# A second tile table, a shorter lead and a lighter router on a graph layer with eight experts

## The chip, the cores and the metric

The kernel runs on one NeuronCore of one Trainium2 chip. The metric is the device time of one execution in microseconds; the kernel before takes 863.07 us, the median of three runs (862.66 to 867.12).

## The reference, cut to what matters

`x` is 64 x 128 x 256 in float32, so 8192 tokens of 256 features; `adj` is 128 x 128. There are two layers, each added to its input after a normalisation over the features:

```python
def gnn(x, adj, weight, bias):
    deg_inv_sqrt = where(adj.sum(1) > 0, rsqrt(adj.sum(1)), 0)
    norm_adj = adj * deg_inv_sqrt[:, None] * deg_inv_sqrt[None, :]
    return einsum('nm,bmo->bno', norm_adj, x @ weight) + bias
def ffn(x, Wg, bg, W1, W3, W2):               # 8 experts, hidden width 512
    top_vals, top_idx = top_k(x @ Wg + bg, 2) # two experts for each token
    gate = softmax(top_vals)                  # spread over the experts
    for each expert: y += gate[expert] * ((silu(x @ W1) * (x @ W3)) @ W2)
x = x + gnn(layernorm(x)); x = x + ffn(layernorm(x))
```

## The kernel before, in words

The work has two parts. **Part one** runs over 16 groups of 512 tokens (`NG` = 16, four blocks of 128, `G` = 4), in numbered steps 0 to 16. A group's step loads its rows (`xg`), takes their statistics on VectorE (`statistics1`), normalises on ScalarE (`normalise1`), multiplies with the adjacency and the weight on TensorE (`z`, `gnn`), adds the residual on VectorE (`residual`, counted by `h1_done`), stores it, and normalises again (`normalise2`, `high_parts` on ScalarE, `low_parts` on POOL: each value is kept as the sum of two float16). A step later the group is finished: TensorE turns the rows and multiplies with the router (`finish`), VectorE chooses the two experts of each token (`route`), TensorE counts how many earlier tokens chose the same expert (`picks_before`), VectorE makes slots out of that (`places`), and POOL scatters the rows to each expert's region in DRAM, eight indirect DMAs per group (`scatter`).

**Part two** runs over 71 tiles of 256 scattered rows (`NT` = 71). A tile's rows are loaded and turned by a DMA (`load_tile`, on SP's queue), TensorE makes four blocks of two products (48 matmuls, L1356), ScalarE and VectorE make the hidden rows of them (`silu` L610, `hid` L1077, the high part L600, the low part L1063), TensorE multiplies the tile before down (24 matmuls, L1328, in `down`), VectorE scales the result (`scale_y` L1100) and POOL adds it to the output with two indirect DMAs (`add`, L534). Each add waits until the add before has landed; VectorE's `take_target` (L1057) waits for the add two tiles back.

**The lead.** The expert weights have to be prepared first. In steps 1 to 4 their squares are made, two experts a step: ScalarE squares two of the three pieces of each expert (L673), VectorE the third (L1126), and TensorE sums them (`sum_squares`). In step 4 the sum gives one scale (`scales`). In steps 4, 5, 6 and 7 the weights of two experts a step are cut into a high and a low float16 half: ScalarE makes the high halves (`cut_weights`, six pieces a step, L686), VectorE five low halves (`low_weights`, L971), POOL the sixth (L510 and L515). The halves of an expert are written over the float32 weights of the expert before, so a piece waits for the low half of that one. `LEAD` = 7 is the last step without tiles.

**The tables.** Which tile takes which expert's rows depends on the counts. VectorE builds a table (`early_table`) behind step 7 out of the first `ROUTED` = 6 groups: it can promise `EARLY` = 17 full tiles. Steps 8 to 14 each do a group and two tiles, 14 tiles (`INTERLEAVED`). Step 15 ("last") has a group and no tile, step 16 ("end") finishes group 15. Tile 14 follows, then the table of the rest (`late_table`, then `located` behind tile 15), which needs all 16 groups. SP stores eight blocks of padding rows behind the ends of the regions (L435) as soon as the counts are known, and then waits for padding, all scatters and the table before it loads tile 17.

The order on each engine is written out by hand: each engine has its own program of steps, in order, and all waits are on semaphores. SP's and POOL's DMAs go through their own queues in the order of issue.

Of the kernel before, what the change touches and what calls it, by code (L numbers as in the profile page):

```python
# [41 lines left out]
def build(nc, x, adj, gnn_w, gnn_b, wg, bg, w1, w3, w2, out):  # L42
# [26 lines left out]
    LEAD = 7  # L69
    ROUTED = LEAD - 1  # L70

    EARLY = ROUTED * PER_GROUP - (E - 1)
    PER_STEP = 2
    SQUARES, CUTS = 4, 4
    PAIR = 2
    FIRST_CUT = SQUARES
    assert HC * D == PIECE and PAIR * SQUARES == E and PAIR * CUTS == E and FIRST_CUT + CUTS == LEAD + 1
    INTERLEAVED = PER_STEP * (NG - 2 - LEAD)
    assert (NG - LEAD) % 2 == 1 and INTERLEAVED < EARLY and (NT - EARLY) % 2 == 0

# [4 lines left out]

    DVE_LINKS = {"cut": 36, "tiles": 36}
# [10 lines left out]
    with ExitStack() as ctx:  # L97
# [60 lines left out]
        mean_var = sb("mean_var", [P, 2, G, 2], F32)  # L158
        std = sb("std", [P, 2, G], F32)
# [18 lines left out]
        full = sb("full", [P, E], F32)  # L178
# [83 lines left out]
        picks_ready = sem("picks_ready")  # L262
        before_ready = sem("before_ready")
        places_ready = sem("places_ready")
        squares_act = sem("squares_act")
        squares_dve = sem("squares_dve")
# [33 lines left out]
        def phase1_steps(engine, step, between, steps=None):  # L300

            def pairs(n0, n1, kind):

                base = steps.at + steps.done if steps is not None else 0
                with engine.Fori(0, (n1 - n0) // 2) as i:  # L310
                    for k in range(2):
                        if steps is not None:
                            steps.restart(i * (2 * DVE_LINKS[kind]) + (base + k * DVE_LINKS[kind]))
                        step(i * 2 + (n0 + k), (n0 + k) % 2, kind)
                        assert steps is None or steps.done == DVE_LINKS[kind], (kind, steps.done)
                if steps is not None:
                    steps.restart(base + (n1 - n0) * DVE_LINKS[kind])

# [3 lines left out]
            pairs(FIRST_CUT + 1, LEAD, "cut")  # L322
            step(LEAD, LEAD % 2, "cut")
            between()
            step(LEAD + 1, (LEAD + 1) % 2, "tiles")
            step(LEAD + 2, (LEAD + 2) % 2, "tiles")
            pairs(LEAD + 3, NG - 2, "tiles")
            step(NG - 2, (NG - 2) % 2, "tiles")
            step(NG - 1, (NG - 1) % 2, "last")
            step(NG, NG % 2, "end")  # L330

        def early(n, par, k):
# [116 lines left out]
        def _(pool):  # L449
# [88 lines left out]
            def step(n, par, kind):  # L538
# [24 lines left out]
                if kind in ("scales", "cut"):  # L563
                    low_weights(n)
# [900 lines left out]
```

## Time and profile before

| | us |
|---|---|
| median of three runs | 863.07 |
| the profiled execution | 864.95 |
| its span in the profile | 863.2 |
| TensorE busy (matmul) | 750.2, 87% |
| VectorE busy | 561.3, 65% |
| ScalarE busy | 420.1, 49% |
| POOL busy | 421.1, 49% |

The numbers of the profile belong to one execution, which is not that of the median. Times in the rows count from the start of its span. PE is TensorE, DVE VectorE, ACT ScalarE. The time in brackets behind a row is how long the engine stood idle before it and what ended that. Several instructions of one line that follow each other are one row with their count.

### The profile page before, as it was taken

The numbers are of one execution on the slowest core, as the hardware profiler recorded it, in microseconds if no ns is written. First come the engines' busy times: TensorE is split into PE (matmuls) and PEld (weight loads), VectorE is DVE, ScalarE is ACT, GpSimd is POOL, SyncE is SP. The second block draws the span as 40 slices with busy tenths as digits, with TensorE's granted clock in tenths as the row PEclk, the third lists the DMA queues.
The fourth block names the chain that finished last, engine by engine and source line by source line (L and its number), as shares of the span: only waits on it lengthen the run. The fifth ranks groups of instructions, "written<-read, shape, count | busy, mean of one in ns | idle before, by whom it ended". The sixth has DMA issues, their size and how long they took to land. (4 is left out here: it accounts for less than half of the span.)

```text
span 863.2 us, 23445 instructions
## 1 busy us (share of the span) xinstructions
PE 750.2 (87%) x6460; PEld 636.5 (74%) x6461; DVE 561.3 (65%) x2041; ACT 420.1 (49%) x1010; POOL 421.1 (49%) x365
## 2 busy tenths in 40 slices
PE   4688456689999999859699999999999999999992
PEld 3455344467777878748588888888888888888881
DVE  5667798876778777745565655665565556655651
ACT  3657676446566676632334434443444344434431
POOL 2247677537655666666334334433443344334433
PEclk9889676689999999969799999999999999999997
DMA  6983333346355564526454445445544444455433
GB/s 235 331 289 116 99 100 99 99 117 159 91 115 118 128 146 106 93 71 196 66 72 68 55 74 74 67 57 73 74 64 59 74 74 61 62 74 74 61 50 37
DMA packets 149662, 88.08 MB, mean 102 GB/s; under 512 B 100209, under 2 KB 141298, under 8 KB 149618
## 3 DMA queue, kind: packets, MB, share of 16 engines
q1 hardware_dynamic: 122866, 51.08, 25.0%
q0 software_dynamic: 26752, 36.46, 23.3%
q8 instruction: 22, 0.36, 0.2%
q14 instruction: 22, 0.18, 0.1%
HBM read 21.89 MB, written 47.00 MB: 80 GB/s over the span
## 5 line engine op out<-in xcount | busy, mean ns | idle before, releaser
L1356 PE MATMUL bank<-xt,weights 128*128 128x256 f16 x3408 | 391.5, 275 | 8.7 <-DMA xt<-routed 8.2
L1356 PEld LDWEIGHTS bank<-xt,weights 128*128 x3408 | 335.4, 99 | 51.7 <-issue 9.3
L534 POOL DMA_INDIRECT out_dram<-y,target x142 | 222.6, 1568 | 302.8 <-DVE y L1100 260.3
L610 ACT ACTIVATE silu<-bank,silu_scale 128x256 f32<-128x256 f32 x284 | 134.1, 472 | 220.3 <-PE bank L1356 203.2
L1328 PE MATMUL bank<-weights,shared 128*128 x1704 | 197.8, 273 | 0.8 <-DVE shared L1063 0.3
L1328 PEld LDWEIGHTS bank<-weights,shared 128*128 128x128 f16 x1704 | 165.8, 98 | 22.6 <-issue 3.1
L600 ACT CAST shared<-shared 128x256 f16<-128x256 f32 x284 | 113.5, 400 | 93.8 <-DVE shared L1077 93.8
L499 POOL DMA_INDIRECT routed<-rows,slot_index x128 | 130.6, 1020 | 58.2 <-issue 58.2
L1077 DVE SCALAR_TENSOR_TENSOR shared<-bank,up_scale,silu 128x256 f32<-128x256 f32 x284 | 131.7, 481 | 37.4 <-ACT silu L610 34.6
L1063 DVE TENSOR_TENSOR shared<-shared 128x256 f16<-128x256 f32 x284 | 121.6, 428 | 15.5 <-ACT shared L600 1.9
L1057 DVE CAST target<-staged 128x2 uint32<-128x2 int32 x71 | 12.1, 170 | 146.0 <-DMA out_dram<-y,target 146.0
L1240 PE MATMUL bank<-gw_sb,zt 128*128 128x256 f32 x256 | 85.3, 463 | 0.0
L488 POOL TENSOR_TENSOR rows<-xn,rows 128x256 f16<-128x256 f32 x64 | 51.0, 952 | 69.8 <-ACT rows L660 69.6
L1100 DVE TENSOR_SCALAR y<-bank,gate 128x256 f32<-128x256 f32 x142 | 62.1, 479 | 5.4 <-PE bank L1328 5.4
L1240 PEld LDWEIGHTS bank<-gw_sb,zt 128*128 128x128 f32 x256 | 50.5, 219 | 14.5 <-issue 3.3
L1223 PE MATMUL bank<-adj_t,xn 128*128 128x128 f32 x256 | 43.2, 309 | 3.5 <-ACT xn L592 3.5
L1238 PE MATMUL bank<-bias,ones 3*128 3x256 bf16 x64 | 19.3, 302 | 30.9 <-ACT zt L631 25.3
L845 DVE TENSOR_TENSOR h<-bank,xg 128x256 f32<-128x256 f32 x64 | 26.5, 420 | 29.6 <-PE bank L1240 29.6
L1223 PEld LDWEIGHTS bank<-adj_t,xn 128*128 128x128 f32 x256 | 41.1, 221 | 6.2 <-issue 3.6
L1238 PEld LDWEIGHTS bank<-bias,ones 3*128 3x128 bf16 x64 | 5.9, 92 | 45.0 <-ACT zt L631 25.7
L631 ACT COPY zt<-bank 128x256 f32<-128x256 f32 x64 | 22.7, 367 | 31.4 <-PE bank L1223 31.1
L649 ACT ACTIVATE xn<-h,shift,inv_std 128x256 f32<-128x256 f32 x64 | 35.0, 591 | 5.0 <-DVE shift L835 5.0
(143 smaller groups left out, 564.3 us busy)
## 6 DMA issues: line engine op xcount, KB each, us to landing
weights<-in_L_ffn_W_dram SPq DMA_DIRECT2D x24, 512.0 KB, 7.8
xg<-in_x_dram SPq DMA_DIRECT2D x16, 512.0 KB, 5.2
out_dram<-h SPq DMA_DIRECT2D x16, 512.0 KB, 3.5
out_dram<-y,target POOLq DMA_INDIRECT x142
routed<-pad_rows SPq DMA_DIRECT2D x8, 264.0 KB
routed<-rows,slot_index POOLq DMA_INDIRECT x128
xt<-routed SPq DMA_TRANSPOSE x71, 3.8
xr<-routed SPq DMA_DIRECT2D x71, 8.0 KB
```

Of the source, the lines that this page charges most:

```text
L488: nc.gpsimd.tensor_tensor(rows16[:, par, t, D:2 * D], xn2[:, par, t, :], rows16[:, par, t, 0:D], ALU.subtract).then_inc(low_ready, 1)
L499: pool.indirect_dma_start(routed, bass.IndirectOffsetOnAxis(ap=slot_index[:, par, k, t:t + 1], axis=0), rows[:, par, t, :], None).then_inc ...
L534: pool.indirect_dma_start(out, bass.IndirectOffsetOnAxis(ap=target[:, par, c:c + 1], axis=0), y[:, par, c, :], None, compute_op=ALU.add).t ...
L600: nc.scalar.copy(hh[:, par, 0, hc, :], hid[:, hc, :]).then_inc(hid_high, 1)
L610: nc.scalar.activation(silu[:, hc % 2, :], bank[hc][:, 0:TILE], ACT.Silu, scale=silu_scale[:, 0:1]).then_inc(silu_ready, 1)
L1063: nc.vector.tensor_tensor(hh[:, par, 1, hc, :], hid[:, hc, :], hh[:, par, 0, hc, :], ALU.subtract).then_inc(hid_low, 1)
L1077: nc.vector.scalar_tensor_tensor(hid[:, hc, :], bank[hc][:, TILE:2 * TILE], up_scale[:, 0:1], silu[:, hc % 2, :], ALU.mult, ALU.mult).then ...
L1100: scaled = nc.vector.tensor_scalar(y[:, par, c, :], y_bank(i, par, c), gate[:, par, c:c + 1], None, ALU.mult)
L1223: mm = nc.tensor.matmul(bank[t % 2][:, c * P:(c + 1) * P], xn[:, par, t, c * P:(c + 1) * P], adj_t[:, :], start=True, stop=True)
L1240: mm = nc.tensor.matmul(o, zt[:, t % 2, c * P:(c + 1) * P], gw_sb[:, c, :], start=False, stop=(c == KC - 1))
L1328: mm = nc.tensor.matmul(y_bank(i, par, c), hh[:, par, a, hc, c * P:(c + 1) * P], halves[:, bass.ds(w + ((4 + b) * PIECE + hc * D), D)], st ...
L1356: mm = nc.tensor.matmul(bank[hc][:, side * TILE:(side + 1) * TILE], halves[:, bass.ds(w + ((2 * side + a) * PIECE + k * HID + hc * P), P)] ...
```

## The change

- `LEAD` is 5 instead of 7: six groups, not eight, go ahead of the first tile. Steps 4 and 5 each cut the weights of four experts instead of two (`CUT_IN`).
- There are three tables. The first counts 4 groups (`EARLY` = 9 tiles), the second counts 8 groups behind step 8 (`COUNTED`, `MID` = 25 tiles), the third counts all. Steps 6 to 15 do a group and two tiles each and step "end" does two tiles, 22 in all. Step "last" is gone. SP and TensorE wait for the second table at tile 9, for the third at tile 25. SP stores the padding between the loads of tiles 23 and 24.
- ScalarE makes all three squares of each expert, VectorE none.
- The routing on VectorE: one instruction makes both one-hots, one makes both products of `places`; the three values written beside each row and the token numbers are made by POOL (`note`, ahead of each scatter); epsilon and the scale of the second normalisation go into ScalarE's square root. VectorE waits for the note of the group before.
- The loops over steps are written out in full, without hardware loops.

```diff
-    LEAD = 7
+    LEAD = 5
     ROUTED = LEAD - 1
     EARLY = ROUTED * PER_GROUP - (E - 1)
+    COUNTED = 8
+    MID = COUNTED * PER_GROUP - (E - 1)
-    INTERLEAVED = PER_STEP * (NG - 2 - LEAD)
+    INTERLEAVED = PER_STEP * (NG - LEAD)
+    CUT_IN = {SQUARES: (0, 1), SQUARES + 1: (2, 3)}
...
             def load_tile(i, par):
+                if isinstance(i, int) and i == EARLY:
+                    sp.wait_ge(tiles_ready, 2)
+                    for q in range(2):
+                        sp.wait_ge(scattered[q], 16 * TOP * G * COUNTED // 2)
...
+            def note(n, par):
+                pool.wait_ge(picks_ready, n + 1)
+                if not is_first(n, 2):
+                    pool.wait_ge(scattered[par], (n - par) * (8 * TOP * G))
+                if not is_first(n):
+                    pool.wait_ge(token_ready, n)
+                pool.sem_inc(pool_passed)
+                nc.gpsimd.tensor_tensor(rows[:, par, :, MARGIN], top8[:, :, 0], top8[:, :, 1], ALU.subtract)
+                nc.gpsimd.tensor_copy(rows[:, par, :, TOKEN].bitcast(I32), token[:, :])
+                nc.gpsimd.tensor_copy(rows[:, par, :, FIRST], top_index[:, :, 0]).then_inc(noted, 1)
+                pool.wait_ge(noted, n + 1)
+                pool.sem_inc(pool_passed)
+                nc.gpsimd.tensor_scalar(token[:, :], token[:, :], G * P, None, ALU.add).then_inc(token_ready, 1)
             def scatter(n, par):
+                note(n, par)
                 pool.wait_ge(low_ready, (n + 1) * G)
...
                 if kind == "end":
                     low_parts(n - 1, 1 - par)
-                    scatter(n - 2, par)
+                    add(*early(n - 1, 1 - par, 1))
                     scatter(n - 1, 1 - par)
-                    add(INTERLEAVED - 1, (INTERLEAVED - 1) % 2)
+                    add(*early(n, par, 0))
+                    add(*early(n, par, 1))
...
             def lead_step(n, par, kind):        # ScalarE
                 if kind == "cut":
-                    cut(0)
+                    cut(0, 0, 1)
                 take_z(n, 2)
                 if kind == "cut":
-                    cut(1)
+                    cut(0, 2, 3)
...
-                square("scales", (0, 1), (1, 0), (1, 1))
+                square("scales", (0, 1), (0, 2), (1, 0), (1, 1), (1, 2))
                 square("squares", (0, 0))
+                if kind == "cut":
+                    cut(0, 4, 5)
...
+            def mid_table():                    # VectorE, behind step 8
+                counted(2, TURN, 0)
+                remaining()
+                shared_out(MID - EARLY, left)
+                located(EARLY, MID, coef, first[:, 0:1])
+                given_out(MID - EARLY, left)
...
                 dve.wait_ge(logits_taken, n + 1)
+                if not is_first(n):
+                    dve.wait_ge(noted, n)
...
             def lead_step(n, par, kind):        # VectorE
                 if kind == "cut":
-                    low(0)
-                square(0)
+                    low(0, 0, 1)
                 residual(n, par, range(2, G))
+                if kind == "cut":
+                    low(0, 2, 3)
...
                 if kind == "scales":
                     scales()
-                    low(0)
-                low(1, 2, 3, 4)
+                    low(0, 0, 1, 2, 3, 4)
+                else:
+                    low(0, 4)
+                low(1, 0, 1, 2, 3, 4)
...
-            tiles_after(dve, tile_or_first, {
-                INTERLEAVED: late_table,
-                INTERLEAVED + 1: lambda: located(EARLY, NT, coef, first[:, 0:1])})
+            late_table()
+            tiles_after(dve, tile, {INTERLEAVED: lambda: located(MID, NT, coef, first[:, 0:1])})
```

## Rows read from the trace of the kernel before

**Rows 1.** Busy time by stretch: from:to, length, busy us and count of each engine, clock, DMA

```profile
73.00:180.10 107.10, 67.96 (x397) 48.27 (x394) 90.75 (x311) 64.70 (x115) 68.69 (x61) 0.72 0.31 98
180.10:358.00 177.90, 166.25 (x1517) 139.37 (x1516) 132.93 (x573) 113.50 (x268) 113.52 (x110) 0.98 0.53 121
...
416.90:846.80 429.90, 429.60 (x3912) 383.52 (x3912) 256.43 (x811) 176.70 (x486) 169.54 (x109) 0.99 0.46 66
```

**Rows 2.** TensorE's timeline: start, length, engine, line, operation, count, idle time before

```profile
180.13 6.49 PE L1356 MATMUL bank<-xt,weights 128*128 128x256 f16 x48
...
280.75 1.06 PE L1223 MATMUL bank<-adj_t,xn 128*128 128x128 f32 x8
...
332.63 1.06 PE L1223 MATMUL bank<-adj_t,xn 128*128 128x128 f32 x8
...
339.61 5.40 PE L1356 MATMUL bank<-xt,weights 128*128 128x256 f16 x48
...
357.99 1.06 PE L1223 MATMUL bank<-adj_t,xn 128*128 128x128 f32 x8
...
392.79 5.40 PE L1356 MATMUL bank<-xt,weights 128*128 128x256 f16 x48
...
416.88 7.54 PE L1356 MATMUL bank<-xt,weights 128*128 128x256 f16 x48 [8.21 <-DMA xt<-routed]
...
458.31 5.40 PE L1356 MATMUL bank<-xt,weights 128*128 128x256 f16 x48
```

**Rows 3.** ScalarE's timeline in step 4

```profile
83.47 2.95 ACT L673 ACTIVATE shared<-weights 128x1024 bf16<-128x1024 f32 x3
...
92.62 4.26 ACT L686 ACTIVATE weights<-weights,w_scale 128x1024 f16<-128x1024 f32 x4 [1.29 <-DVEq L964]
...
98.76 2.17 ACT L686 ACTIVATE weights<-weights,w_scale 128x1024 f16<-128x1024 f32 x2
```

**Rows 4.** VectorE's timeline: last step of the lead, first table, third table

```profile
143.44 1.40 DVE L824 BATCH_NORM_STATS2 stats<-xg 128x6 f32<-128x256 f32 x4
...
163.99 1.28 DVE L971 SCALAR_TENSOR_TENSOR weights<-weights,w_scale 128x1024 f16<-128x1024 f32 x1 [0.23 <-ACT weights L686]
...
165.38 1.71 DVE L1016 TENSOR_SCALAR count_i<-count 128x8 int32<-128x8 f32 x1
...
167.33 2.06 DVE L1019 CAST full<-count_i 128x8 f32<-128x8 int32 x1
...
172.24 0.17 DVE L1031 TENSOR_TENSOR first<-expert_tmp,full 128x8 f32<-128x8 f32 x1
...
200.45 0.42 DVE L845 TENSOR_TENSOR h<-bank,xg 128x256 f32<-128x256 f32 x1 [1.27 <-PE bank L1240]
...
394.83 0.17 DVE L1019 CAST whole<-count_i 128x8 f32<-128x8 int32 x1
...
407.93 0.17 DVE L1057 CAST target<-staged 128x2 uint32<-128x2 int32 x1 [7.61 <-DMA out_dram<-y,target]
...
412.05 0.88 DVE L1077 SCALAR_TENSOR_TENSOR shared<-bank,up_scale,silu 128x256 f32<-128x256 f32 x2
```

**Rows 5.** POOL's timeline

```profile
3.65 0.13 POOL L472 IOTA token<- 128x4 int32 x1
...
154.31 1.24 POOL L499 DMA_INDIRECT routed<-rows,slot_index  x1 [3.08 <-issue]
...
165.18 1.89 POOL L510 TENSOR_TENSOR weights<-weights,w_scale 128x1024 f32<-128x1024 f32 x1 [0.44 <-ACT weights L686]
167.25 2.12 POOL L515 TENSOR_TENSOR weights<-weights 128x1024 f16<-128x1024 f32 x1 [0.18 <-POOL weights L510]
...
325.52 1.57 POOL L534 DMA_INDIRECT out_dram<-y,target  x1 [3.49 <-DVE y L1100]
...
331.03 0.99 POOL L499 DMA_INDIRECT routed<-rows,slot_index  x1 [2.08 <-issue]
...
401.48 1.62 POOL L534 DMA_INDIRECT out_dram<-y,target  x1 [0.31 <-issue]
```

## What the change does to the time: the prediction

> **What bounds the kernel now.** I read the page's slices first, then the busy time by stretch, then TensorE's own timeline, then the other engines' timelines where TensorE stands still. The stretches are what the reader should see first [rows 1]: from 416.9 us on, TensorE is busy for 429.6 of 429.9 us, 54 tiles one after the other; from 180.1 to 358.0, groups and tiles interleaved, for 93% (166.25 of 177.90); but of the 107.1 us between 73.0 and 180.1 only 68 are matmul. TensorE's timeline adds that after step 15's start (357.99) tile 17 waits 8.21 us for its rows and then runs its 48 matmuls in 7.54 us, where tile 22 takes 5.40 [rows 2]. So what is to be had lies ahead of the first tile (180.13) and between 357.99 and tile 18. Tiles and group work themselves only move: they are TensorE's time wherever they stand.
>
> The cleanest yardstick is therefore the start of tile 22, which both kernels pass with all 16 groups done: 458.31 before [rows 2]. Behind it both run the same 49 tiles.
>
> **Part 1: the lead.** Up to step 3 nothing but VectorE's and ScalarE's load changes. ScalarE gets the third square of each expert: two more per step, 0.95 us each (three took 2.95 [rows 3]). I count 0.5 us of them in steps 1 to 3, because ScalarE waits there for landings anyway, and 1.9 us in step 4, where five instead of three squares stand in a row ahead of the sum. Bounds: 0 (all under waits) to 7.6 (all eight in series). The first cut then starts at 92.62 + 2.5 = 95.1.
>
> Step 4 now cuts two pairs. One cut is 1.07 us, and `normalise2` takes the 1.9 us between the end of the four cuts (96.88) and 98.76 [rows 3]. Four cuts, `normalise2`, two cuts: 103.4. POOL then makes its two pieces, 4.2 us (165.18 to 169.37 [rows 5]), so until 107.8; the third cut of the second pair waits for that, since it writes over the piece POOL reads. Four cuts more: 112.0, VectorE's last low part 112.3.
>
> Step 5 likewise, with a group around it. Before, the last such step ran on VectorE from 143.44 to 165.19, 21.75 us for one pair [rows 4]. In the new one POOL is the chain. Its scatter began 10.9 us into that step (154.31 [rows 5]); three more cuts now stand ahead of the high parts on ScalarE: +3.2. Eight scatters, 10.3 us, go ahead of POOL's weights in its queue. Then pair 2's piece 4.2, then the four cuts of pair 3 that waited for it and the last low part, 4.7. Sum 33.3: step 5 ends at 145.6. I take that; the lower bound is 21.75 + 6 cuts (6.4) = 28.2, if scatter and cuts overlap better, the upper one 38, if the two waits of cuts for VectorE's low parts (each behind a residual) also fall on the chain.
>
> From the last low part to the first tile it was 14.94 us (165.19 to 180.13 [rows 2, 4]): the table, one route, a step's statistics and products. The same order stands there now, so the time carries over; the lighter routing (one instruction for two one-hots, three row writes and the token step moved to POOL, no added-epsilon instruction, no second scale) takes about ten short instructions out of it, 0.17 us at most each by the cast of 394.83 [rows 4]; -1.2, between -0.5 and -2. First tile: 145.6 + 13.8 = 159.4, which is 20.7 earlier.
>
> **Part 2: ten steps with tiles.** 177.86 us were seven of them, from the first tile to the start of step 15 (357.99). The three last were 77.24 together (280.75 to 357.99), TensorE at its pitch [rows 2]. Three more steps: 255.1. So step "end" begins at 414.5 plus what is added:
> - *The second table* on VectorE between steps 8 and 9. The first took 7.2 us (from the last low part's end at 165.2 to 172.4), of which two 8-element instructions had 1.71 and 2.06, where the same cast later took 0.17 [rows 4]. Without these 3.4 us it is 3.8, plus 0.5 for the two subtractions and a link: 4.3. VectorE waits 1.27 us for TensorE at a step's start [rows 4], so 3.0 reaches TensorE through `h1_done`. Bounds: 0 to 7.7 (full contention). Its result isn't late: tile 9 loads at the end of step 9, a whole step on.
> - *The note on POOL*: four instructions of 4 elements. The nearest row, the token's iota, has 0.13 us [rows 5]; with two semaphore round trips I take 0.8 per group, bounds 0.4 and 4 (1.0 for each, as a scatter's issue, 0.99). In a steady step it lies in POOL's idle time: 2.08 us before the scatter and 3.49 before the add [rows 5]. Only in step 6, where two scatters are queued, do its 0.8 + 0.8 delay the next low parts: +1.0. VectorE's `max` now waits for the note of the group before; in steps 7 to 15 that is a step old, in step 6 it is made about 2 us ahead of need.
> - *VectorE's lighter step*: 0, bounds 0 and -0.5 a step; TensorE is the pitch there.
>
> The "end" step: a tile step without the group's products, which are the 6.98 us between 332.63 and 339.61 [rows 2]: 25.7 - 7.0 = 18.7, +1.0 for `finish` with nothing to cover it. Tile 22 starts at 414.5 + 4.0 + 19.7 = 438.2, 20.1 us earlier than before. In that the two groups moved behind the first tile cost about 10 us each (a step less two tiles), and what stood idle between 357.99 and tile 18 pays for them.
>
> **Part 3: what is late next.** The third table still hangs on the last group. Before, POOL's first add after the scatters was issued at 401.48 [rows 5], it landed for VectorE's target at 407.93, and `located` (2.7 us) stood behind, so tile 16's hidden rows began at 412.05, 19.3 us after tile 15's start at 392.79 [rows 2, 4]. Now only one scatter (the last group's) is queued, but it begins later against the tiles: as in row 331.03, 1.6 us ahead of the next step (332.63). It ends 8.7 us after tile 22's start, which is where the two scatters ended after tile 15's (401.48 - 392.79). So VectorE is blocked in the same place, tile 23's hidden rows come at about +19.3, and tile 24 wants them at +15.7, two tiles of 7.86 (tile 17 to tile 22 took 41.43, five tiles and the 2.14 of the slow one): a stall of 4.1 with the way over ScalarE, and 1.0 for a lowered clock behind it (2.1 came behind the 8.21). On SP the eight pads now stand ahead of tile 24's load. Before, tile 17 was the first load behind them and started 24.1 us after tile 15, but that load also waited for `located`; without that I take the pads to be over by +16 to +18, under VectorE's +19.3. Tile 25 waits for the table, +19, and a load: the 4.8 us from tile 16's hidden rows to tile 17's start (412.05 to 416.88) put it at +24, and it is wanted at +27.7: covered. Bounds: 0 to 10.3 (the whole stall and clock of before).
>
> **Sum**, against the profiled execution: 863.2 - 20.1 + 5.1 = 848.2 span, and 1.75 around it as before (864.95): 850.0. That execution lay 1.9 above the median of the runs, so 848.1.
>
> **A rule of the skill against the change.** The last cast of the first table took 2.06 us while POOL's L515 ran (167.25 to 169.37), and 0.17 beside POOL's scatter issues [rows 4, 5]. The Trainium skill, GPSIMD Engine Reference, section 1 Specifications, says that GpSimd's SBUF interface is shared with VectorE, with contention for VectorE's two-port modes or two SBUF inputs; its section 4.1 Engine selection wants elementwise work on VectorE. By the trace the rule holds; moving four small instructions to POOL is against it.
>
> **Rivals.**
> 1. *Contention and the old stall* (the rule's case): POOL's notes and weight pieces hold VectorE up, the second table costs 7.7, tile 24 stalls as tile 17 did. 848.1 + 4.7 + 5.2 = 858. For it: the 2.06 row. Against: at the second table's place POOL issues scatters, beside which small instructions ran at 0.17.
> 2. *The lead shortens more, and no stall*: step 5 at its lower bound (-5.1), the last scatter done in time (-5.1): 838. Against: the in-order POOL queue.
> 3. *Two pairs a step don't fit*: the cuts serialise over ScalarE, VectorE and POOL; squares +5.1 more, step 5 at 38 (+4.7): 858 as well. The change then doesn't do what it says, as two steps cost what four did.
> 4. *Slower: POOL becomes the pitch of the tile steps.* Its slack in a step is 2.08 + 3.49 = 5.6 us. From a note of 5.6 us on, each us costs ten. To lose the 15 us and 5 more it would take 7.6 us, 1.9 per instruction: 868. For it: POOL is in order and every scatter is now behind a wait for VectorE's picks. Against: the small POOL row has 0.13.
>
> **How the numbers follow.** Forecast 0.52 (its own range 843 to 853), rival 1 0.15, rival 2 0.16, rival 3 0.10, rival 4 0.07. What a measurement here can tell from no change is about 0.5%, 4.3 us: faster means under 858.8. Half of rivals 1 and 3 spill over that, giving 0.82 faster, 0.11 same, 0.07 slower. The range runs from rival 2 to just short of rivals 1 and 3: 839 to 857.
>
> **What would show it.** Right: first tile of L1356 at 155 to 164; a POOL wait of the cuts in step 5; a step 9 about 3 us longer; start of tile 22 at 435 to 442; one TensorE wait of 3 to 5 us two tiles later, on ScalarE or VectorE rather than on rows. Wrong: a first tile after 168, tile steps above 27 us with POOL without idle time, or a stall of 8 us at tile 24 or 25.

## The result, and the profile after

The changed kernel takes 859.8 us (median of eight runs, 855.49 to 860.8) beside 865.79 for the kernel before on the same chip (eight runs, 862.66 to 868.01): a ratio of 0.9917, interval 0.9896 to 0.9937. Two later sets of runs gave 0.9900 (0.9863 to 0.9937) and 0.9911 (0.9879 to 0.9943). So it is faster, by about 0.9%, where 848.1 us and 1.7% were forecast, and the median lies above the forecast's whole range of 839 to 857. The profiled execution took 856.92 us with a span of 855.0, 8.2 less than the span before; the forecast was 15.0 less.

Busy time by stretch in the changed kernel (columns as in [rows 1]): step 4's start to the first tile, to step "end", to tile 22, to the last tile.

```profile
71.30:161.30 90.00, 43.31 (x233) 29.56 (x233) 62.03 (x175) 55.20 (x84) 46.87 (x47) 0.65 0.22 71
161.30:416.30 255.00, 240.76 (x2192) 203.19 (x2191) 191.69 (x751) 165.20 (x383) 171.94 (x202) 0.98 0.55 121
416.30:442.60 26.30, 20.48 (x192) 17.25 (x190) 13.19 (x54) 12.64 (x31) 17.64 (x21) 0.87 0.39 79
442.60:828.80 386.20, 381.82 (x3483) 341.04 (x3481) 232.00 (x741) 156.77 (x432) 156.17 (x103) 1.00 0.49 74
```

The third row is the odd one: two tiles and the finish of a group took 26.3 us, though TensorE had 20.5 us of work. TensorE's timeline there and where the other engines catch up with it:

```profile
161.32 6.42 PE L1337 MATMUL bank<-xt,weights 128*128 128x256 f16 x48
...
196.66 0.61 PE L1233 MATMUL bank<-ident,rows 128*128 128x128 f16 x8 [2.79 <-POOL rows L481]
...
199.97 4.90 PE L1337 MATMUL bank<-xt,weights 128*128 128x256 f16 x24
...
416.30 5.40 PE L1337 MATMUL bank<-xt,weights 128*128 128x256 f16 x48
421.54 2.78 PE L1309 MATMUL bank<-weights,shared 128*128 x24
429.56 0.98 PE L1233 MATMUL bank<-ident,rows 128*128 128x128 f16 x8 [5.24 <-POOL rows L481]
...
432.87 4.52 PE L1337 MATMUL bank<-xt,weights 128*128 128x256 f16 x24
...
437.35 2.78 PE L1337 MATMUL bank<-xt,weights 128*128 128x256 f16 x24
...
462.88 7.15 PE L1337 MATMUL bank<-xt,weights 128*128 128x256 f16 x48 [4.38 <-DVE shared L1082]
```

These answer [rows 2]: the first tile starts at 161.32 (before 180.13), step "end" at 416.30, tile 22 about 442.6 (before 458.31), and tile 24 has the stall that tile 17 had (4.38 us instead of 8.21). Twice TensorE waits for POOL's low parts (L481), and the 24 matmuls behind such a wait take 4.90 and 4.52 us instead of 2.78.

### The profile page after: what moved, and what is told of

It is laid out like the page before. It is cut to its first block and busy times, and to the rows that moved or that the text cites. A ratio compares the mean times of both kernels' runs of the same rounds, so it can differ in the third digit from the quotient of the medians.

```text
span 855.0 us, 22863 instructions
## 1 busy us (share of the span) xinstructions
PE 741.9 (87%) x6457; PEld 631.4 (74%) x6462; DVE 542.7 (63%) x1911; ACT 437.9 (51%) x1027; POOL 425.8 (50%) x431
## 5 line engine op out<-in xcount | busy, mean ns | idle before, releaser
L620 ACT ACTIVATE silu<-bank,silu_scale 128x256 f32<-128x256 f32 x284 | 133.9, 472 | 196.6 <-PE bank L1337 175.5
L509 POOL DMA_INDIRECT routed<-rows,slot_index x128 | 127.2, 993 | 48.8 <-issue 48.8
L1068 DVE TENSOR_TENSOR shared<-shared 128x256 f16<-128x256 f32 x284 | 132.9, 468 | 15.8 <-ACT shared L610 2.5
L1220 PE MATMUL bank<-gw_sb,zt 128*128 128x256 f32 x256 | 81.3, 445 | 0.0
L481 POOL TENSOR_TENSOR rows<-xn,rows 128x256 f16<-128x256 f32 x64 | 46.9, 948 | 67.0 <-ACT rows L670 67.0
L1220 PEld LDWEIGHTS bank<-gw_sb,zt 128*128 128x128 f32 x256 | 48.2, 209 | 13.4 <-issue 2.2
L641 ACT COPY zt<-bank 128x256 f32<-128x256 f32 x64 | 22.8, 366 | 38.7 <-PE bank L1203 38.1
```

The lines of the kernel that those rows point to most:

```text
L481: nc.gpsimd.tensor_tensor(rows16[:, par, t, D:2 * D], xn2[:, par, t, :], rows16[:, par, t, 0:D], ALU.subtract).then_inc(low_ready, 1)
L509: pool.indirect_dma_start(routed, bass.IndirectOffsetOnAxis(ap=slot_index[:, par, k, t:t + 1], axis=0), rows[:, par, t, :], None).then_inc ...
L620: nc.scalar.activation(silu[:, hc % 2, :], bank[hc][:, 0:TILE], ACT.Silu, scale=silu_scale[:, 0:1]).then_inc(silu_ready, 1)
L1068: nc.vector.tensor_tensor(hh[:, par, 1, hc, :], hid[:, hc, :], hh[:, par, 0, hc, :], ALU.subtract).then_inc(hid_low, 1)
L1220: mm = nc.tensor.matmul(o, zt[:, t % 2, c * P:(c + 1) * P], gw_sb[:, c, :], start=False, stop=(c == KC - 1))
```

## The experiments

All edits are to the changed kernel. "First tile", "step end" and "last tile" are starts in the one profiled execution; times are medians, and the ratio is to the kernel before on the same chip.

**First set: four parts undone or mended one by one.**

*e1_lead7*, the long lead of before, everything else kept (each step of the lead cuts one pair again):

```diff
-    LEAD = 5
+    LEAD = 7
-    CUT_IN = {SQUARES: (0, 1), SQUARES + 1: (2, 3)}
+    CUT_IN = {SQUARES + q: (q,) for q in range(CUTS)}
```

> The changed kernel with LEAD = 7 again: eight groups ahead of the first tile, two experts' weights cut a step, everything else of the change kept (three tables, step end with tiles, note on POOL, all squares on ScalarE). Theory A: the short lead is worth nothing, since a group's step ahead of the first tile costs about 22 us and behind it about 10 beside two tiles, while the cuts that were its other half stay; the first tile comes at about 178 (161.3 in the changed kernel), step end starts tile 18 at about 408, and tile 22 would start within 3 us of the changed kernel's 442.6. Ratio to before 0.988 to 0.994. Rival B: the lead's 19 us are the gain; then this is 10 to 19 us slower than the changed kernel, ratio 1.003 to 1.015.

*e2_squares_back*, the third square of each expert on VectorE again:

```diff
-                square("scales", (0, 1), (0, 2), (1, 0), (1, 1), (1, 2))
+                square("scales", (0, 1), (1, 0), (1, 1))
+                square(0)
+                square(1)
```

> The changed kernel with the third square of each expert back on VectorE. Theory A: in the changed kernel the first cut starts at 94.86 against 92.62 before, which is ScalarE's extra squares; here it comes 2 us earlier, and so does the first tile, and the end: 2 us faster than the changed kernel, ratio to before about 0.989. Rival B: the waits for landings hide it, or VectorE pays it back: no difference (0.992).

*e3_note_back*, the three row writes and the token step on VectorE again, in `route`:

```diff
             def scatter(n, par):
-                note(n, par)
...
+                nc.vector.tensor_tensor(rows[:, par, :, MARGIN], top8[:, :, 0], top8[:, :, 1], ALU.subtract)
+                nc.vector.tensor_copy(rows[:, par, :, FIRST], top_index[:, :, 0])
+                mark(nc.vector.tensor_copy(rows[:, par, :, TOKEN].bitcast(I32), token[:, :]))
```

> The changed kernel with the three values beside each row and the token numbers written by VectorE again (no note on POOL). Theory A: the note is 1.5 us of POOL beside VectorE's work; without it TensorE's wait for POOL's low parts in step 7 falls from 2.79 + 0.54 to under 1.5 us and that in step end from 5.24 to about 4, against 0.3 us a step more on VectorE; in all -1 to +2 us against the changed kernel. Rival B: the note and its contention with VectorE are the main cause of the missing gain: 4 to 7 us faster.

*e4_end_low*, the last group's low parts made by VectorE, ahead of `take_target` of step "end"'s first tile:

```diff
                 if kind == "end":
-                    low_parts(n - 1, 1 - par)
...
+                    tile(*early(n, par, 0), before_target=last_low_parts)
```

> The changed kernel with the low parts of the last group, and the copy of its turned rows, made by VectorE ahead of the wait for the target of tile 20, instead of by POOL behind the scatter of group 14 and an add. Theory A: step end has no products that cover POOL's low parts; TensorE's wait of 5.24 us there (and 1.9 for the lowered clock behind it) goes, tile 22 starts 5 to 7 us earlier; the stall of tile 24 (4.38) hangs on POOL's scatter and grows by 0 to 4 us. In all 2 to 6 us faster than the changed kernel. Rival B: the wait for the add of tile 18 takes the place (VectorE is blocked until 430.4 either way): under 1 us.

Measured, in the order above: 851.45 (0.9851, interval 0.9818 to 0.9883), 853.71 (0.9877, 0.9848 to 0.9907), 851.91 (0.9863, 0.9829 to 0.9896) and 852.59 us (0.9859, 0.9825 to 0.9892). The changed kernel itself wasn't in this set. Against its ratios of 0.990 to 0.992 all four lie lower, by 0.2 to 0.7 points, and the intervals of the long lead and the low parts are clear of the first one above (0.9896 to 0.9937). None is clear of the two later ones. So these four ratios alone show little, and the traces have to say what each edit did.

- e1_lead7: both theories missed the time, which is under theory A's 0.988 to 0.994. Tile 22 starts at 441.18, within 3 us of the changed kernel's 442.62, as theory A had it. But with the long lead the stall of 4.3 us falls on tile 20, ahead of tile 22, and with the short one on tile 24, behind it. At the last tile it is 821.1 against 828.8.
- e2_squares_back: theory A held. ScalarE's first cut begins at 92.72 instead of 94.86 and the first tile at 158.86 instead of 161.32.
- e3_note_back: step 7 takes 28.2 us instead of 31.2, since the wait of 2.79 us at 196.66 is gone, and the first tile comes at 158.95, 2.4 us sooner, which no theory had. The wait in step "end" stays (5.17). The last tile starts at 823.5, 5.3 us sooner: with the short lead the note on POOL costs about what rival B said, not theory A's -1 to +2, though by the intervals that isn't shown, and contention isn't the reason (see below).
- e4_end_low: step "end" takes 24.1 us instead of 26.3. That is less than half of theory A's 5 to 7. By the ratios the kernel is 3.5 to 5 us faster, in theory A's range, but the trace doesn't bear that out: its last tile starts 0.5 us sooner. The wait falls from 5.24 to 3.08 us and names another engine:

```profile
428.89 1.61 PE L1242 MATMUL bank<-ident,rows 128*128 128x128 f16 x16 [3.08 <-DVE rows L1162]
```

**Second set: the end of part one, and the lead again.** *a0_after* is the changed kernel itself.

> The changed kernel itself, as the yardstick for the edits to it on the same chip. If the four edits before (851.5 to 853.7 us, ratio 0.985 to 0.988) each bought what their traces show (tile 24 starts 1 to 5 us earlier), it lies at 856 to 858, ratio 0.991 to 0.993. If most of their gain was only this chip, it lies at 852 to 854.

*e5_split*, tile 20's add on POOL between the halves of the last scatter:

```diff
-                    scatter(n - 1, 1 - par)
+                    scatter(n - 1, 1 - par, range(0, 2))
                     add(*early(n, par, 0))
+                    scatter(n - 1, 1 - par, range(2, G))
                     add(*early(n, par, 1))
```

> Tile 20's add on POOL is moved between the two halves of the last group's eight scatters. Theory A (the stall at tile 24 is POOL's queue: VectorE is blocked for tile 20's target until that add has landed, and the hidden rows stand behind): the add starts some 5 us earlier, VectorE's wait of 8.14 us falls to 3 to 4, the stall of 4.4 us and the lowered clock's 1.75 behind it go or shrink under 1 us; 5 us less than the changed kernel. The wait of 5.2 us in step 'end' stays. Rival B (it is the landing itself, or SP's loads behind the pads, not the place in the queue): stall stays within 1 us, time the same. Rival C: the second half of the scatters now lands 3 to 4 us later and the loads of tile 25 and 26 wait for it: a new stall of 2 to 4 us a tile later, net 0 to -2 us.

*e6_both* has the edits of e4_end_low and e5_split together:

> Both edits at the end of part one: the last group's low parts on VectorE instead of POOL, and tile 20's add between the halves of the scatter. Theory A (step 'end' is POOL's serial queue of low parts, adds and scatters, with no group's products to cover it; the two edits take different pieces off it): the low parts alone left a wait of 3.1 us (of 5.2) and a stall of 3.6 us; with both, the stall of tile 24 goes too: 4 to 6 us under the kernel with the low parts alone, 6 to 9 us under the changed kernel. Rival: the two take the same piece (what one frees, the other had freed), and it is within 2 us of the better of the two alone.

*e7_l7_both* is e6_both with `LEAD = 7`:

> The same two edits with the lead of before (eight groups ahead of the first tile; second and third table and all else of the change kept). Theory A (the shorter lead by itself is worth nothing: 17 to 20 us earlier at the first tile, two groups moved behind it at 10 us each): within 2.5 us of the kernel with both edits and the short lead, on either side. With the long lead alone the changed kernel was no worse than with the short one (851.5 us; step 'end' wait 5.3, stall 4.3), so both edits should take the same 6 to 9 us off it. Rival (a short lead is worth having once step 'end' is mended, because then its idle time is no longer paid back): 4 us or more slower than the short lead with both edits.

Measured: 857.52 (0.9900), 855.31 (0.9875, 0.9846 to 0.9905), 851.01 (0.9838, 0.9805 to 0.9870) and 842.84 us (0.9734, 0.9703 to 0.9764). The changed kernel came out where a0_after expected it, so most of the first set's gain wasn't the chip. The split alone gave 2.2 us, not 5, inside the intervals. Tile 24 now waits for its load instead: that is rival C in kind and in size (a new stall of 2 to 4 us), though it falls on tile 24 and not on the tile behind.

```profile
460.82 7.08 PE L1339 MATMUL bank<-xt,weights 128*128 128x256 f16 x48 [2.23 <-DMA xt<-routed]
```

Both edits gave 6.5 us under the changed kernel, in theory A's range of 6 to 9. Against the low parts alone it is 1.6 us by the medians of two sets and 1.8 by the ratios, which is what the rival said and not theory A's 4 to 6. The traces settle it for this stage. From the start of step "end" to the start of tile 25 the changed kernel took 56.2, 56.9 and 56.1 us in its three traces, 54.2 with the low parts, 55.1 with the split and 47.4 with both. So together they take 9 us off this stretch, and one by one 2 and 1: e4_end_low still stalls at tile 24 behind VectorE (3.55 us, then 8.16 instead of 5.40), e5_split behind the tile's load, and e6_both waits there for 0.65 us.

The surprise is the last kernel: with the long lead it is 8.2 us faster still. Theory A expected less than 2.5 us either way and its rival expected it slower, so both missed; only the 6 to 9 us for the two edits came out (8.6, from 851.45). In e7_l7_both the end of part one, step "end" to tile 18 and tile 20, reads:

```profile
375.90 5.40 PE L1357 MATMUL bank<-xt,weights 128*128 128x256 f16 x48
381.14 2.78 PE L1329 MATMUL bank<-weights,shared 128*128 x24
386.99 1.66 PE L1253 MATMUL bank<-ident,rows 128*128 128x128 f16 x16 [3.07 <-DVE rows L1173]
...
399.88 5.40 PE L1357 MATMUL bank<-xt,weights 128*128 128x256 f16 x48
...
416.88 5.41 PE L1357 MATMUL bank<-xt,weights 128*128 128x256 f16 x48 [1.12 <-DMA xt<-routed]
```

The step takes 24.0 us (375.90 to 399.88), and of the stall behind it 1.1 us is left, with no lowered clock after it (5.41).

**Third set: combinations.** *e9_heavy_l7* is e1_lead7 with the note back and VectorE's merged and dropped instructions undone:

```diff
-                link(nc.vector.tensor_tensor(
-                    onehot[:, :, :, :], expert_no[:, :].unsqueeze(1).unsqueeze(1).to_broadcast([P, TOP, G, E]),
...
+                for k in range(TOP):
+                    mark(nc.vector.tensor_tensor(onehot[:, k, :, :],
...
+                    mark(nc.vector.tensor_tensor(place_of[:, k, :, :], onehot[:, k, :, :], place[:, :, :], ALU.mult))
...
+                nc.vector.tensor_scalar(mean_var[:, which, :, 1], mean_var[:, which, :, 1], EPS, None, ALU.add
+                                        ).then_inc(ready, 1)
...
+                    link(nc.vector.tensor_scalar(inv_std[:, which, :], inv_std[:, which, :], X_SCALE, None, ALU.mult))
```

> The long lead (eight groups) and the three tables, with all of VectorE's lighter routing undone: the four small row writes and the token step back on VectorE, two instructions for the two one-hots and for the two place products, the epsilon and the second scale as instructions of their own. Left of the change: the second table, tiles in every step to the end, the squares on ScalarE. Theory A (the gain of about 13 us is mostly the end of part one, where two steps without tiles and an 8.2 us stall went, and the lighter routing gives 0.3 to 0.4 us in each of eight tile steps and 1 to 2 ahead of the first tile): 3 to 5 us slower than the same kernel with the lighter routing (851.5, ratio 0.985), so a ratio of 0.989 to 0.991 and a step pitch of 25.7 to 25.9 instead of 25.4. Rival (the lighter routing is where the gain is): ratio 0.996 or more. Rival (it gives nothing, as forecast for the steps): within 1.5 us of it.

*e10_l7_note* is e7_l7_both with the edit of e3_note_back:

> The long lead with both edits of step 'end', and the four note instructions back on VectorE. Theory A (the note delays POOL's low parts in the first full tile step, where two scatters are queued; TensorE waits 1.8 us for them and pays a lowered clock behind it, and it makes nothing faster elsewhere): 1.5 to 3 us faster than with the note on POOL (842.8). Rival (VectorE's four more instructions lengthen each of eight tile steps by 0.2 us or more): the same or up to 1 us slower.

*e11_best* is that with the edit of e2_squares_back too:

> As the kernel before, and the third square of each expert back on VectorE. Theory A (ScalarE is what the squares' steps wait for, VectorE has room there; with the short lead this put the first tile 2.5 us earlier): 2 to 3 us faster again, 837 to 839 us, ratio 0.967 to 0.970. Rival (with one pair cut per step VectorE is as full as ScalarE): within 1 us.

*e12_short_all* is e11_best with `LEAD = 5`:

> The same edits (low parts of the last group on VectorE, the add between the halves of the last scatter, the note and the third square back on VectorE), with the short lead of the change: six groups ahead of the first tile. Theory A (the short lead costs: it saves 15 to 17 us ahead of the first tile, less than the 19.4 us that two groups cost behind it at 9.7 each, a tile step less two tiles, and 3 to 5 us more in the first three tile steps): 5 to 8 us slower than with the long lead. Theory B (what it cost was POOL's note in its first full step and the stall at the end, both now gone): within 2 us of it.

Measured: 856.33 (0.9863, 0.9833 to 0.9893), 844.08 (0.9718, 0.9689 to 0.9748), 841.95 (0.9699, 0.9670 to 0.9729) and 848.19 us (0.9752, 0.9718 to 0.9786). The short lead costs 6.2 us here too (the intervals touch), so theory A of e12_short_all held. The third square on VectorE gave 2.1 us, as expected in size, but inside the intervals. The note on VectorE gave nothing that shows (0.9718 against 0.9734): the step behind the first tile's was 27.1 us instead of 30.5, but tile 20 waited 1.95 us for its load and then ran 7.14 us, where e7_l7_both had 1.12 and 5.41. That expectation was a miss in the time, and right in the step that it named. The price of the heavy routing stayed unclear, 1.0 us by the ratios and 4.9 by the medians of two sets, hence the last set. Its last five tile steps took 26.0 us in the mean (expected 25.7 to 25.9), those of e10_l7_note 25.5.

**Fourth set: what the gain is made of.** *c_lead7* is e1_lead7 again, *a1_after* the changed kernel again, *e13_heavy_only* is c_lead7 with the heavy instructions as in e9_heavy_l7 but the note left on POOL, *e14_tables_only* is e9_heavy_l7 with the third square back on VectorE: left of the change are the second table and tiles in every step to the end.

> The change with the long lead (eight groups ahead of the first tile), as before, now beside the changed kernel itself and two others on one chip. Theory (the short lead costs 6 to 8 us, as it did with other edits: 842.8 against 851.0, 842.0 against 848.2): 5 to 8 us faster than the changed kernel beside it. Rival (it costs less while the stall at the end is still there): 0 to 4 us.

> The changed kernel itself beside the three others: 857 to 860 us, ratio about 0.990 to 0.992, as in two sets of runs before.

> The long lead, the three tables, the note on POOL and the squares on ScalarE as in the change; only VectorE's merged and dropped instructions undone (two instructions for the one-hots and for the place products, epsilon and second scale). Theory A (they make each tile step 0.35 to 0.4 us longer, eight of them, and the way to the first tile 1 to 2): 3.5 to 5 us slower than the long lead with all of the change. Theory B (TensorE is the pitch and covers them): within 1.5 us.

> The long lead, all of VectorE's lighter routing undone (the note too) and the third square back on VectorE: left of the change are the second table and tiles in every step of part one to its end. Theory A (the whole net gain of the change is the end of part one, where two steps without tiles and an 8.2 us stall stood; what the lighter routing adds, the short lead and the squares take away again): as fast as the whole change or up to 5 us faster, 853 to 858 us, ratio 0.984 to 0.991. Theory B (the lighter routing is what the gain rests on): ratio 0.996 or more, no gain left.

Measured beside 865.41 for the kernel before: 848.39 (0.9806, 0.9767 to 0.9845), 856.81 (0.9911, 0.9879 to 0.9943), 854.93 (0.9885, 0.9848 to 0.9922) and 855.07 us (0.9882, 0.9837 to 0.9928). Read as steps from before to the change (differences of medians of one set; each carries some 3 to 4 us to either side):

| from | to | us |
|---|---|---|
| before, 865.4 | second table, tiles to the end, 855.1 | -10.3 |
| that | with note, squares and lighter routing, 848.4 | -6.7 |
| of that the merged and dropped instructions, 854.9 | 848.4 | -6.5 |
| that, long lead | with the short lead, 856.8 | +8.4 |

So theory A of e14_tables_only held (the tables give as much as the whole change), and theory A of e13_heavy_only gave the right sign, with 6.5 us instead of 3.5 to 5. The trace of e13_heavy_only has 3.8 us of it at the last tile (824.5 against 820.7). For the short lead the interval of c_lead7 is clear of the changed kernel's, and this is the second pair of that kind after e6_both and e7_l7_both. One part of the change is in every kernel here and untested: the loops over the steps written out in full. The first line of the table holds it too.

**Why the short lead costs.** The same two stretches, first c_lead7 (step 4 to the first tile, then to step "end"), then a1_after:

```profile
72.20:177.30 105.10, 63.85 (x397) 45.55 (x394) 82.55 (x267) 70.70 (x122) 72.19 (x78) 0.76 0.32 102
177.30:375.80 198.50, 190.09 (x1739) 160.13 (x1738) 153.07 (x599) 130.53 (x303) 136.82 (x162) 0.99 0.53 123
```

```profile
72.80:162.00 89.20, 41.09 (x234) 28.06 (x231) 62.04 (x175) 55.16 (x84) 46.82 (x46) 0.67 0.23 72
162.00:415.90 253.90, 240.34 (x2193) 202.63 (x2192) 190.78 (x751) 165.31 (x383) 172.53 (x202) 0.99 0.55 122
```

Step "end" of c_lead7 starts at 376.14, so its second stretch is 198.8 us. Two groups less save 15.9 us ahead of the first tile (105.1 against 89.2), though they take 22.8 us of TensorE's work with them: its idle time rises from 41.3 to 48.1 us, at a lower clock. Behind it the two steps more cost 55.1 us (253.9 against 198.8), and their four tiles are worth 31.5 (four of 7.86, as in the prediction). Net 55.1 - 31.5 - 15.9 = +7.7 us; the last tile starts at 820.7 and 828.3, 7.6 apart. Two steps of the pitch of 25.4 would be 50.8. The other 4.3 us are the first steps with tiles: the step after the first tile's took 30.5 us instead of 28.8, and the two behind that 25.9 and 27.9 instead of 25.4 and 25.3; in c_lead7 the second table falls into the first full step, which is lengthened anyway. TensorE's idle rows inside the short lead's last steps in a1_after:

```profile
113.86 0.39 PE L1218 MATMUL bank<-bias,ones 3*128 3x256 bf16 x1 [17.45 <-ACT zt L641]
...
134.51 0.48 PE L1251 MATMUL bank<-wg,rows_t 128*128 128x8 f16 x12 [5.53 <-ACT rows_t L649]
...
147.48 0.39 PE L1218 MATMUL bank<-bias,ones 3*128 3x256 bf16 x1 [9.33 <-ACT zt L641]
```

In c_lead7 the longest such wait is 8.01 us. The cuts of two pairs stand in a row on ScalarE, and the group's copies behind them. A lead with a group per pair fills more of that time with work that TensorE must do anyway.

## Why the prediction was wrong, by its own steps

**The yardstick.** Tile 22 was forecast at 438.2 and started at 442.6, 15.7 us earlier than before instead of 20.1. From there to the last tile it was 386.2 us where before had 379.9 (458.31 to 838.2): 6.3 more, for a stall forecast at 5.1; it was 6.1 with the clock behind it. The end behind the last tile was 1.2 longer. That is 4.4 + 1.2 + 1.2 = 6.8, the whole of the span's miss (8.2 us gained for 15.0); no run shows what made the end longer. The other 4.9 us of the distance from 848.1 to 859.8 are executions that differ: I took 1.9 off because the profiled execution of before lay that much above the median of three runs, and the one of the changed kernel lay 2.9 below its median. The same kernel of before had medians of 863.1 to 867.7 in the sets of runs here. In the 4.4 itself three errors meet: +1.9 in part 1, -4.1 in part 2 and +6.6 in step "end". That the second took most of the third away is luck.

**Part 1, the lead: right to 1.9 us.** First tile 161.3 for 159.4. ScalarE's first cut began at 94.86 for 95.1, VectorE's last low part ended at 146.8 for 145.6, with the wait of the cuts for POOL's piece that was forecast (2.89 us at 141.95). The table and what follows took 14.5 us for 13.8, 0.4 less than before and not the 1.2 less that the lighter routing was to give.

**Part 2, ten steps: 4.1 too much.** 255.0 for 259.1. The second table cost VectorE 4.5 us (4.3 forecast), and the step with it was 1.7 us longer instead of 3.0. Step 7 was 31.2 us: POOL's note and two scatters ahead of the low parts, the place that the prediction had named, but with 2.8 us of waiting and 2.1 of lowered clock for the 1.0 forecast. From its first row to the scatter behind it a note took 1.46 us there (168.28 to 169.74, and 179.95 to 181.41), not 0.8. Against that the pitch: 25.5 us in the mean of the last five steps for 25.75. I had put VectorE's lighter step at 0, bounds 0 and -0.5, because TensorE is the pitch; without what step 7 and the second table added (2.6 us over the first full step of before, and 1.7) the ten steps are 250.7 for 255.1, so -0.4 each, near the far bound. With the long lead the stretch from the first tile to step "end" was 198.8 us in c_lead7 and 204.5 in e13_heavy_only (178.57 to 383.11), so 5.7 us over eight steps and a half. A second pair says the same: 201.8 in e9_heavy_l7 against 196.6 in e10_l7_note, which differ ahead of step "end" only in this.

**The step that failed is "end" with 19.7 us: it took 26.3.** It was priced as a step without the group's products, 25.7 - 7.0 + 1.0. That is TensorE's work; the term needed POOL's. The rows were there in the trace of before. In step 14, which starts at 332.63, POOL's low parts, and then TensorE's turning of the rows that needs them, are:

```profile
344.23 3.33 POOL L488 TENSOR_TENSOR rows<-xn,rows 128x256 f16<-128x256 f32 x4
```

```profile
347.47 1.06 PE L1253 MATMUL bank<-ident,rows 128*128 128x128 f16 x16
```

The low parts begin 11.6 us into the step and end as TensorE gets there, with no slack left. Take the 6.98 us of products away and TensorE is there 7 us before them. The trace of before even has the wait itself. Its step 15 has a group's products and no tile, so TensorE is early there too:

```profile
371.39 1.03 PE L1253 MATMUL bank<-ident,rows 128*128 128x128 f16 x8 [6.25 <-POOL rows L488]
```

The prediction took the whole of that stage for idle time to be won, and priced what is left uncovered in "end" at 1.0. In the changed kernel POOL's rows at the end of part one are (start, length, idle time before):

```profile
423.31 0.97 POOL L509 DMA_INDIRECT routed<-rows,slot_index  x1 [0.31 <-issue]
424.59 1.61 POOL L545 DMA_INDIRECT out_dram<-y,target  x1 [0.30 <-issue]
426.50 1.57 POOL L545 DMA_INDIRECT out_dram<-y,target  x1 [0.30 <-issue]
427.53 3.12 POOL L481 TENSOR_TENSOR rows<-xn,rows 128x256 f16<-128x256 f32 x4
```

They begin 11.2 us into step "end", as in any step (402.04, and the step began at 390.91, in step 15), behind the scatter and the add of the step before. ScalarE had the high parts ready by 424.8. So POOL's queue was what TensorE waited for: 5.24 us of wait and 1.7 us of lowered clock (4.52 for 2.78). Together 7.0, which is the group's products that were taken out. A step without them saved nothing. The test is the low parts off POOL: in the six traces with them on VectorE step "end" took 23.0 to 24.1 us (24.1 in e4_end_low), in the other eleven of the changed kernel and its variants 26.2 to 27.7. So POOL's queue is shown for 2 to 3 of the 6.6 us. The rest stands behind another engine's order: in e4_end_low the low parts begin at 427.97 on VectorE, behind the tile's hidden rows, with ScalarE's high parts ready at 426.3, and TensorE still waits 3.1 us and runs 5.04 instead of 2.78 after it. No run takes that away, so none reached 19.7 us, and whether it can be reached is open.

**Part 3, the stall: right.** 4.38 us and 1.75 of clock for 4.1 and 1.0, and by the mechanism forecast: tile 23's hidden rows began 19.5 us after tile 22's start, for 19.3. VectorE's rows at that place answer 407.93 of [rows 4]:

```profile
458.23 0.17 DVE L1062 CAST target<-staged 128x2 uint32<-128x2 int32 x1 [8.14 <-DMA out_dram<-y,target]
...
462.15 0.88 DVE L1082 SCALAR_TENSOR_TENSOR shared<-bank,up_scale,silu 128x256 f32<-128x256 f32 x2
```

**The signs.** Three came as named: the first tile at 161.3, the cuts' wait for POOL in step 5, and one wait of 4.4 us two tiles behind tile 22, on VectorE. Step 9 was 1.7 us longer, not 3, and tile 22 missed its 435 to 442 by 0.6.

**The rivals.** Rivals 1 and 3 came nearest to the time (858 both), and neither happened: the second table wasn't at 7.7 and tile 24's stall was half of the old one; the first cut began at 94.9, not 5 us later, and step 5 took 33.6 us (from VectorE's last low part at 113.2), 0.3 more than forecast and not 4.7. Rival 4's four notes never reached POOL's pitch. What no rival said is that the lead's two groups aren't worth moving. The prediction had the sum for it, 20.7 gained against "about 10 us each" behind the first tile, and read that as no loss; the gain compared with before also held the routing's share, and the loss left out the first steps.

**Contention.** At the second table no instruction of 8 elements took more than 0.28 us, so the 2.06 of [rows 4] didn't come back there. At the first table it did, again beside POOL's weight piece, and it ended as that piece did (150.89 and 150.86):

```profile
148.83 2.06 DVE L1008 CAST whole<-count_i 128x8 f32<-128x8 int32 x1
148.74 2.12 POOL L526 TENSOR_TENSOR weights<-weights 128x1024 f16<-128x1024 f32 x1 [0.18 <-POOL weights L520]
```

By the Trainium skill, GPSIMD Engine Reference, section 1 Specifications, the two engines share an interface to SBUF; these rows agree. The note's rows on POOL look like contention too, and aren't. In step 5 one takes 0.21 us, in step 15 0.79:

```profile
124.64 0.21 POOL L493 TENSOR_TENSOR rows<-top 128x4 f32<-128x4 f32 x1
...
411.02 1.55 POOL L545 DMA_INDIRECT out_dram<-y,target  x1 [0.30 <-issue]
412.02 0.79 POOL L493 TENSOR_TENSOR rows<-top 128x4 f32<-128x4 f32 x1
```

The second begins inside the row of the add's DMA (until 412.57) and ends 0.24 us behind it. The same 0.77 and 0.78 stand at 204.07 and 436.96, behind such an add and with VectorE idle throughout. So the long rows hold the rest of the DMA ahead of them in POOL's queue, and no run shows that VectorE slowed the note.

## What to carry to other kernels

When a step loses one engine's work, price what is left from every engine's queue in that step: the work that went may have been the cover of a transfer or a slower engine, and here all 7.0 us of it came back as a wait and a lowered clock. Look for a step that already lacks that work: the kernel before had one, with a wait of 6.25 us in it. A stage where the engine that bounds the whole stands idle is the place to put its unavoidable work, so shortening a lead by moving groups out of it can lose although the first tile starts 16 us sooner; compare the last tile, not the first. Edits at the end of a stage can pay together: in the traces of that stretch the low parts took 2 us off, the split 1 and the pair 9. By the medians the pair gave 6.5, and with the long lead kept the kernel e11_best runs at 841.95 us, 3.0% under the kernel before (interval 2.7 to 3.3), e7_l7_both at 842.84.

## What the runs showed of the hardware

A wait of TensorE often costs more than itself. In step "end" the granted clock was 0.87, after 0.98 in the steps before: part of it ran at 1.2 instead of 2.4 GHz. The 24 matmuls a few instructions behind its wait took 4.2 to 5.3 us instead of 2.78 in all kernels that came from the change (waits of 3.1 to 5.6 us), and the 48 of the tile behind the stall 6.8 to 8.2 us instead of 5.40 (waits of 1.9 to 4.6), but 5.49 us in e13_heavy_only behind 3.57 us, and 5.41 behind 0.65 and 1.12 us. That is 1.4 to 2.8 us that belong in the sum, not surely. VectorE's merged instructions mattered although VectorE was busy for only 75% of the tile steps (191.69 of 255.00). That its short instructions stand in one chain with TensorE and ScalarE within each step is how I read it; no run shows that by itself.
